# Two slabs of field pairs formed by TensorE transposes, a second pairs buffer, and stacked left-over rows in a two-layer field-interaction kernel

## The edit

Slabs 0 and 1 no longer use spread copies, and slab 1 no longer goes through the scratch: VectorE multiplies the fields with rows on the partitions, TensorE transposes the products, and ScalarE copies them to `pairs` (for slab 0, VectorE copies two of five chunks). `pairs` has two buffers. The left-over rows of two neighbouring slabs are stacked in one tile of 96 rows with their high and low parts, and multiplied in one fp32r matmul a slab. Filter chunks 1 to 3 of the second layer are asked for before the gathers are waited for, and half 0 of slab 0 goes through all its steps ahead of half 1. The leads are set anew.

```diff
+EARLY = 2
 FULL = FIELDS // 2 // SHIFTS
 LAST = FULL
 LAST_FIELDS = FIELDS // 2
 CHUNKS = FULL + 1
-FOLDS = CHUNKS + 1
+PAIR_COLS = FULL * P + LAST_FIELDS
+BLOCKS = 3
+BLOCK_K = BLOCKS * FIELDS
+TWO = 2
+FOLDS = FULL + TWO
...
-    "x0": [29], "pairs": [46, 43, 40, 37, 34], "layer 1": [26, 24, 22, 20, 18], "finish": [12], "low": [11], "sum": [-7],
+    "x0": [29],
+    "pairs": [50, 46, 42, 38, 34], "last high": [31], "last low": [29],
+    "layer 1": [26, 23, 20, 17, 15], "finish": [12], "low": [11], "sum": [-7],
 }
 
 EARLY_LEAD = {
-    1: LEAD | {"pairs": [25, 23, 21, 19, 17], "layer 1": [17, 15, 14, 12, 11], "finish": [8], "low": [7], "sum": [-17]},
-    2: LEAD | {"pairs": [41, 39, 37, 35, 33], "layer 1": [22, 20, 18, 16, 14]},
+    1: LEAD | {"x0": [32], "multiply": [32, 31, 30, 29, 28], "copy": [30, 28, 26, 24, 22],
+               "transpose": [28, 26, 24, 22, 20], "layer 1": [17, 16, 15, 14, 13], "finish": [9], "low": [8],
+               "sum": [-17], "pairs": [], "last high": [], "last low": []},
 }
+LATER_LEAD = LEAD | {"multiply": [], "copy": [], "transpose": []}
...
+VECTOR_COPIES = [1, 3]
+W1_HIGH = [3, 5, 6]
+W1_LOW = [2, 4, 5, 6]
 W1_LOW_BY_VECTOR = W1_LOW[-1]
 W1_LOW_AFTER = 13
 W0_LAST_AT = 3
+W0_HIGH_AT, W0_LOW_AT = 8, 17
 MLP_EARLY = [2, 1, 1]
-W1_EARLY = 1
+W1_FIRST, W1_EARLY = 1, 4
...
+def has_last(n):
+
+    return n >= EARLY and (n - EARLY) % TWO == 0
+
+
+def chunks(n):
+
+    return CHUNKS if has_last(n) else FULL
...
+        def x0_pairs(n, half, t):
+
+            tiles = tiles_of(n, half)
+            count = tiles.stop - tiles.start
+            first = (n * TILES + tiles.start) * 2 * FIELDS
+            row_of = [EARLY * TILES * 2 * FIELDS, P]
+            by_tiles = [2 * FIELDS, count]
+            if t < FULL:
+                one = bass.AP(x0_twice, first, [row_of, by_tiles, [1, FIELDS], [0, SHIFTS]])
+                other = bass.AP(x0_twice, first + SHIFTS * t, [row_of, by_tiles, [1, FIELDS], [1, SHIFTS]])
+                to = turning[:, tiles, t * P:(t + 1) * P].rearrange("p j (m s) -> p j m s", s=SHIFTS)
+            else:
+                one = bass.AP(x0_twice, first, [row_of, by_tiles, [1, LAST_FIELDS]])
+                other = bass.AP(x0_twice, first + LAST_FIELDS, [row_of, by_tiles, [1, LAST_FIELDS]])
+                to = turning[:, tiles, FULL * P:]
+            return to, one, other
...
             def read_last(n):
 
+                two = [0 if n + 1 == SLABS else COLS, TWO]
+                if n + 1 < SLABS:
+                    sp.wait_ge(scratch_written[n + 1], 16 * 2)
                 for to, first in ((base_last, 0), (window_last, LAST_FIELDS)):
-                    sp.dma_start(to[:, n % 2, :], fields(n, first, [row, LAST_FIELDS])).then_inc(last_loaded[n], 16)
-
+                    for block in range(BLOCKS):
+                        sp.dma_start(to[block * FIELDS:(block + 1) * FIELDS, n // TWO % 2, :],
+                                     fields(n, first, two, [row, LAST_FIELDS])).then_inc(last_loaded[n], 16)
+
+            for k in range(W1_FIRST, W1_EARLY):
+                read_w1(k)
             sp.wait_ge(gathered_half[0], 16 * HALF_GATHERS)
             for k in range(W1_EARLY, TILE_STEPS):
-                cols = slice(k * STEP_COLS, (k + 1) * STEP_COLS)
-                sp.dma_start(w1_raw[:, cols], w1_in[:, cols]).then_inc(w1_loaded[k], 16)
-            sp.dma_start(fold_a[:, CHUNKS:, :], fold_a_in[:, CHUNKS:, :]).then_inc(last_fold_loaded, 16)
-            sp.dma_start(fold_b[:, CHUNKS:, :], fold_b_in[:, CHUNKS:, :]).then_inc(last_fold_loaded, 16)
-            for n in range(1, SLABS):
-                write_fields(n)
+                read_w1(k)
+            sp.dma_start(fold_a[:, FULL:, :], fold_a_in[:, FULL:, :]).then_inc(last_fold_loaded, 16)
+            sp.dma_start(fold_b[:, FULL:, :], fold_b_in[:, FULL:, :]).then_inc(last_fold_loaded, 16)
+            sp.dma_start(ones[:], ones_in).then_inc(ones_loaded, 16)
+            for n in range(EARLY, SLABS):
+                if has_last(n):
+                    write_fields(n)
                 read_windows(n)
-                read_last(n)
-                if n == 2:
-                    sp.dma_start(ones[:], ones_in).then_inc(ones_loaded, 16)
+                if has_last(n):
+                    if n + 1 < SLABS:
+                        write_fields(n + 1)
+                    read_last(n)
+                if n == EARLY:
                     sp.dma_start(dense[:], dense_t).then_inc(mlp_loaded, 16)
...
+            def round_last(n):
+                act.wait_ge(pairs_ready, pairs_before(n) + CHUNKS)
+                wait(act, layer1_done, cur1_before(n) if n > EARLY else 0)
+                nc.scalar.activation(pairs_last[:], pairs[0:BLOCK_K, n % 2, LAST, :], ACT.Copy).then_inc(last_high, 1)
+
+            def copy_pairs(n, half, t):
+                act.wait_ge(transposed, turned_before(n) + half * CHUNKS + t + 1)
+                k = P if t < FULL else LAST_FIELDS
+                cols, came = (half_cols(half), landing(half, t)) if n == 0 else (slice(0, COLS), layer1_ps[:])
+                nc.scalar.activation(pairs[0:k, n, t, cols], came[0:k, :], ACT.Copy).then_inc(copied_scalar, 1)
...
             def multiply_pairs(n, i):
                 if i == 0:
                     dve.wait_ge(window_loaded[n], 16 * (FULL + 1))
-                    dve.wait_ge(layer1_done, cur1_before(n))
+                    dve.wait_ge(layer1_done, cur1_before(n - 1))
                 if i < FULL:
-                    nc.vector.tensor_tensor(by_tile(pairs[:, i, :]), by_row(window[:, n % 2, i, :]),
+                    nc.vector.tensor_tensor(by_tile(pairs[:, n % 2, i, :]), by_row(window[:, n % 2, i, :]),
                                             by_row(base[:, n % 2, :]), ALU.mult).then_inc(pairs_ready, 1)
                 else:
-                    dve.wait_ge(last_loaded[n], 16 * 2)
-                    nc.vector.tensor_tensor(by_tile(pairs[0:LAST_FIELDS, LAST, :]), by_row(window_last[:, n % 2, :]),
-                                            by_row(base_last[:, n % 2, :]), ALU.mult).then_inc(pairs_ready, 1)
+                    dve.wait_ge(last_loaded[n], 16 * 2 * BLOCKS)
+                    two = n // TWO % 2
+                    wait(dve, last_low, lasts_before(n))
+                    nc.vector.tensor_tensor(by_tile(pairs[0:BLOCK_K, n % 2, LAST, :]), by_row(window_last[:, two, :]),
+                                            by_row(base_last[:, two, :]), ALU.mult).then_inc(pairs_ready, 1)
+
+            def split_last(n):
+                dve.wait_ge(last_high, lasts_before(n) + 1)
+                low = slice(FIELDS, 2 * FIELDS)
+                nc.vector.tensor_tensor(pairs_last[low, :], pairs[low, n % 2, LAST, :],
+                                        pairs_last[low, :].bitcast(F32), ALU.subtract).then_inc(last_low, 1)
...
+            lowered = 0
+            for half in range(HALVES):
+                for k in range(lowered, W1_LOW[half]):
+                    low_w1(k)
+                lowered = W1_LOW[half]
+                transpose_twice(0, half)
+                for t in range(CHUNKS):
+                    multiply_columns(0, half, t)
+                if half > 0:
+                    split_first(half - 1)
+                for t in VECTOR_COPIES:
+                    copy_first_pairs(half, t)
+            for k in range(lowered, W1_LOW[HALVES]):
                 low_w1(k)
-            for t in range(CHUNKS):
-                multiply_first_pairs(0, t)
-                if t == PAIRS_FIRST - 1:
-                    spread_half(1)
-            for half in range(HALVES):
-                transpose_half(half, x0[:, 0, :, :], x0_ready)
-            for k in range(W1_LOW[0], W1_LOW[1]):
+            split_first(HALVES - 1)
...
+            def transpose_columns(n, half, t):
+
+                pe.wait_ge(multiplied, turned_before(n) + half * CHUNKS + t + 1)
+                if n > 0 and t == 0:
+                    pe.wait_ge(lo_ready, cur1_before(n))
+                elif n > 0:
+                    wait_copied(n, half, t - 1)
+                elif half * CHUNKS + t >= MIX_BANKS:
+                    wait_copied(0, 0, half * CHUNKS + t - MIX_BANKS)
+                tiles = tiles_of(n, half)
+                came = landing(half, t) if n == 0 else layer1_ps[:]
+                k = P if t < FULL else LAST_FIELDS
+                for i in range(tiles.stop - tiles.start):
+                    op = nc.tensor.transpose(came[0:k, i * P:(i + 1) * P],
+                                             turning[:, tiles.start + i, t * P:t * P + k], ident[:])
                 op.then_inc(transposed, 1)
...
             def layer1(n, t):
+                if n < EARLY:
+                    if t == 0:
+                        wait_copied(n, 0, LAST)
+                    k = P if t < FULL else LAST_FIELDS
+                    op = nc.tensor.matmul(layer1_ps[:], filter0(t), pairs[0:k, n, t, :], start=(t == 0), stop=(t == LAST))
```

(144 more changed lines are left out.)

86 lines of the change are left out of this document (45 added, 41 removed).

## What the kernel has to compute

```python
e = stack([tbl_f[ids[:, f]] for f in range(32)], axis=1)   # 1024 x 32 fields x 32
x0, prev, outs = e, e, []
for W in (filter_0, filter_1):                             # 32*32 x 128, 32*128 x 128
    z = einsum('bhd,bmd->bhmd', x0, prev).reshape(b, h * m, d)
    prev = relu(einsum('bpd,pn->bnd', z, W[0]))
    outs.append(prev)
z = sum(concatenate(outs, axis=1), axis=-1)                # 1024 x 256
h = relu(concatenate([z, dense_ctx], 1) @ W_top1 + b_top1)
h = relu(h @ W_top2 + b_top2)
y = h @ W_top3
```

## Where the time went without the edit

| | before |
|---|---|
| time, median of 3 runs | 278.07 us (277.84 to 278.32) |
| the profiled execution's own time | 278.07 us |
| its span, slowest core (core 2) | 276.3 us |
| spans of the eight cores | 269.2 to 276.3 us |
| PE (TensorE matmul) busy | 246.8 us, 89% |
| DVE (VectorE) busy | 197.8 us, 72% |
| ACT (ScalarE) busy | 172.6 us, 62% |
| POOL (GpSimd) busy | 215.9 us, 78% |
| mean granted TensorE clock, by core | 0.944 to 0.975 of full |
| DMA, moved | 15.34 MB |

### Its profile

One profiled execution on the slowest core, in us unless ns is written; L12 is line 12 of the kernel. 1 busy time (PEld: TensorE's weight loads), 2 busy tenths in 40 slices (PEclk: granted clock), 3 DMA queues, 4 the chain that ended last, 5 costly groups with the idle time before them and its releaser, 6 DMA issues.

```text
span 276.3 us, 3918 instructions; the slowest of 8 cores (269.2 to 276.3 us)
## 1 busy us (share of the span) xinstructions
PE 246.8 (89%) x990; PEld 181.1 (66%) x990; DVE 197.8 (72%) x590; ACT 172.6 (62%) x600; POOL 215.9 (78%) x209
## 2 busy tenths in 40 slices
PE   7374986994999989997999799989998999999997
PEld 6252764582766866765668466767676767888885
DVE  0344839738955998399957996599739983969971
ACT  1232780473565974786559565787489747998642
POOL 2771687385879899997999798879787996989840
PEclk9978695998699999999999999999999999999999
DMA  4572773775681760481028301460000000000000
GB/s 135 104 207 46 83 107 47 86 85 185 74 123 37 86 112 21 47 121 42 4 37 133 59 2 10 82 132 0 1 0 2 1 0 1 0 4 1 0 2 0
DMA packets 11185, 15.34 MB, mean 56 GB/s; under 512 B 2329, under 2 KB 4906, under 8 KB 11162
## 3 DMA queue, kind: packets, MB, share of 16 engines
q1 hardware_dynamic: 9850, 13.97, 30.7%
q0 software_dynamic: 1024, 0.53, 1.9%
q10 hardware_dynamic: 288, 0.59, 0.8%
HBM read 14.16 MB, written 0.92 MB: 55 GB/s over the span
## 4 chain that ended last, share of the span: by engine, by line
PE 57%; DMA 12%; DVE 10%; issue 8%; SPq 7%; ACT 4%; POOL 1%; DVEq 0%; POOLq 0%
PE mix L802 16%; PE mix L804 14%; PE mix L803 14%; PE layer_ps L782 8%; DVE prod L663 7%; DMA window<-fields_scratch 6%; ACT prod L522 4%; DMA fields_scratch<-land 3%; SPq L395 2%; DVE pairs L620 2%; SPq L389 2%; DMA ids_sb<-in_ids_t 2%; PE mix L842 1%; DVE cur_lo L638 1%; SPq L400 1%
## 5 line engine op out<-in xcount | busy, mean ns | idle before, releaser
L522 ACT ACTIVATE prod<-mix,x 128x128 f32<-128x128 f32 x560 | 155.6, 381 | 74.1 <-PE mix L804 72.4
L663 DVE SCALAR_TENSOR_TENSOR prod<-mix,x,prod 128x128 f32<-128x128 f32 x464 | 127.5, 338 | 42.6 <-PE mix L804 24.7
L802 PE MATMUL mix<-w_hi,cur_hi 128*128 128x512 f32 x256 | 117.1, 458 | 12.0 <-DVE prod L663 11.1
L804 PE MATMUL mix<-w_hi,cur_lo 128*128 128x512 f32 x256 | 102.3, 400 | 0.0
L803 PE MATMUL mix<-w_lo,cur_hi 128*128 128x512 f32 x256 | 102.2, 399 | 0.0
L802 PEld LDWEIGHTS mix<-w_hi,cur_hi 128*128 128x128 f32 x256 | 49.6, 194 | 40.0 <-DVE prod L663 18.1
L803 PEld LDWEIGHTS mix<-w_lo,cur_hi 128*128 128x128 f32 x256 | 49.7, 194 | 15.2 <-issue 6.8
L804 PEld LDWEIGHTS mix<-w_hi,cur_lo 128*128 128x128 f32 x256 | 49.3, 193 | 11.1
L439 POOL TENSOR_TENSOR part<-part,prod 128x512 f32<-128x512 f32 x43 | 55.1, 1281 | 0.7 <-ACT prod L522 0.6
L439 POOL TENSOR_TENSOR part<-prod 128x512 f32<-128x512 f32 x32 | 41.3, 1291 | 15.0 <-ACT prod L522 14.4
L443 POOL TENSOR_TENSOR part<-part,prod 128x512 f32<-128x512 f32 x31 | 41.9, 1351 | 12.0 <-DVE prod L663 9.4
(11 more groups left out here) (59 smaller groups left out, 99.0 us busy)
## 6 DMA issues: line engine op xcount, KB each, us to landing
window<-fields_scratch SPq DMA_DIRECT2D x28, 256.0 KB, 9.6
prod<-in_w SPq DMA_DIRECT2D x7, 256.0 KB
base<-fields_scratch SPq DMA_DIRECT2D x7, 256.0 KB, 6.2
top<-in_top SPq DMA_DIRECT2D x2, 512.0 KB, 9.1
fields_scratch<-land SPq DMA_DIRECT2D x14, 64.0 KB
land<-in_table,idx POOLq DMA_INDIRECT x32, 4.8
fold_b<-in_fold_b ACTq DMA_DIRECT2D x1, 320.0 KB
fold_a<-in_fold_a SPq DMA_DIRECT2D x1, 320.0 KB
```

Of the source, the lines that this page charges most:

```text
L522: op = nc.scalar.activation(prod[:, tile % PROD_TILES, i, cols], mix[(n * STEPS + s) % MIX_BANKS][:, cols], ACT.Copy, scale=x0[:, n, j, h: ...
L663: nc.vector.scalar_tensor_tensor(so_far, mix[(n * STEPS + s) % MIX_BANKS][:, cols], x0[:, n, j, h:h + 1], so_far, ALU.mult, ALU.add).then_ ...
L802: nc.tensor.matmul(bank[:], hi, w1_hi[:, cols], start=True, stop=False)
L804: nc.tensor.matmul(bank[:], lo, w1_hi[:, cols], start=False, stop=True).then_inc(mix_done, 1)
```

## Forecast, written ahead of the run

TensorE sets the pace from layer 2 on, except where it starves early. 6 + 6.5 + 5 + 4 - 4 = 17.5 us, less about 2 for the stall, gave 278 - 16 = 262 us, between 255 and 271.

## Timing with the edit

Change in run time: -5.1%.

The changed kernel took 264.28 us (median of four runs, 262.39 to 266.46), the kernel before 277.95 us (277.48 to 278.32): a ratio of 0.9486, 95% interval 0.9425 to 0.9548, so 13.7 us less. The profiled execution took 266.46 us, the longest of the four; its slowest core is core 3, with a span of 264.7 us, while the other seven ended at 256.3 to 262.0 us. In the other three the slowest core's span was 260.6 to 263.2 us.

What follows compares the result with a forecast made beforehand.

Steps and rivals of the forecast that it cites:

- Slab 1 and, behind it, slab 2 stop waiting for the scratch, 12.5 us: Slabs 1 and 2: with slab 1 off the scratch, its 6 us go and most of slab 2's 6.5 us.
- The start of layer 2, 5 us: Opening: with half 0 of slab 0 served first, layer 2, at 28.00 us before, starts 5 us earlier.
- The fp32r left-over matmul, 4 us: Left-over matmul, 0.86 us in float32, becomes one fp32r pass: 0.6 us in each of six slabs, near 4 us.
- The waits for the stacked rows, 2 us: Near step 30: slab 2's stacked rows need slab 3's scratch and six transfers, perhaps bringing back 2 to 3 us.
- The transposes, 4 us of TensorE: Slab 1: 20 added transposes of 128 columns, about 0.86 us times five, cost 4 us.
- GpSimd caps the early slabs: GpSimd, busy 27.68 of 30 us in 110 to 140 us, keeps early slabs from running much faster than it.

## Afterwards

### Why the time came out where it was forecast, though not all by the forecast's steps

The kernel took 264.28 us where it took 277.95 us, and the forecast was 262 us (255 to 271). The main cause of the gain is two things of about equal size: slab 1 no longer goes through the scratch in HBM (8.7 us when undone), and the leads (the table that sets in which step each instruction stands) have the pair products and layer-1 matmuls of a slab elsewhere and wider apart (10.8 us when undone). Both were undone in a kernel in which each slab has its own left-over rows in float32. The forecast had the first and not the second. Its total was near because other terms were too high, and that is luck.

- *Slab 1 and, behind it, slab 2 stop waiting for the scratch, 12.5 us.* Right in kind, too large. The rows of the kernel before give about 11.6 us: 3.53 us idle and 5 us at a clock of 0.56 (2.2 us), then 4.1 us idle in 60 to 70 us and 10 us at 0.82 (1.8 us). Putting slab 1 back on the scratch, with slab 2's leads of before and each slab's own left-over rows on both sides, cost 8.7 us (271.84 against 263.14 us), and 8.6 us in the mean of all cores. In 45 to 50 us the clock is 1.00 on six cores after the change, but 0.50 and 0.66 on the two others: slab 2's windows still don't land before about 44 us on any core, and VectorE waited for them for up to 10.2 us on a core that started early.
- *The start of layer 2, 5 us.* Mis-sized, and not carried to the end. In the opening some cores stand still for 5 to 10 us with all engines. On cores without this standstill layer 2 starts at 19.4 to 20.5 us where it was 21.1 to 23.1 us; four cores stand still or hesitate for some microseconds in either kernel and start at 25.6 to 29.5 us (before) and at 23.1 to 30.3 us (after). Cores that started at 28.24 and at 19.39 us reached the final layers at 245.29 and 245.09 us. With the filter asked for late again the kernel took 262.92 us, so the early request is worth nothing. The order of the halves, and the eight transposes more that warm TensorE up (36 in place of 28), were not tried alone.
- *The fp32r left-over matmul, 4 us.* The saving is real and was taken too low, but it doesn't reach the time. TensorE saves 1.0 us a slab, where the forecast had 0.6 us. A float32 chunk takes 0.86 us from start to start, the fp32r matmul 0.23 us. The Trainium skill, "FP8 and Floating Point Precision", section "TensorE Precision Notes", has true float32 as four passes; 0.86 against 0.23 us agrees. The middle slabs are 1.3 us shorter with it (27.5 against 28.9 us). Yet with each slab's own rows back in float32 the kernel took 263.14 us, 1.1 us less, well within the spread of the runs: what stacking gains, its waits take back. This is read from the distances between slabs; no run took the waits away and kept the stacking. With the old leads the same stacking was worth 6.1 us (273.43 against 267.37 us).
- *The waits for the stacked rows, 2 us.* This step failed by its size and by what it left out. The wait was seen for slab 2 (4.14 us on core 3), and missed for slab 6, where slab 7's gathers are issued one to a tile and the rows landed at 180.85 us. Together they are 9.1 us of VectorE waits on the slowest core. Slab 5 to 6 took 31.4 and 30.3 us on the two slowest cores and 26.5 or 26.6 us on the others.
- *The transposes, 4 us of TensorE.* Too high by about half: in the timeline the four transposes of a chunk delay the next matmuls by 0.44 us, 2.2 us for the five chunks. On a core that started early TensorE also waited 2.76 and 1.28 us for VectorE's products to transpose. No run took the transposes out by themselves.
- *GpSimd caps the early slabs.* Not borne out. It went from 27.68 to 29.17 us busy of 30, but on no core of the changed kernel does another engine wait for it between 50 and 245 us. The slabs took 27.5 us with the stacked rows and 28.9 us without them, with GpSimd at 97% both times.
- *What the forecast left out: the leads.* Pair products of a slab stand 4 steps apart in place of 3 (2 for slab 2), layer-1 matmuls 3 in place of 2, and the first products are earlier. With the old leads, all else equal, the kernel took 273.97 us against 263.14 us, 10.8 us more (7.6 us in the mean of all cores), and from slab 2 on the slabs went back to 30.9, 30.8, 29.9 and 28.6 us, within half a microsecond of the kernel before. Whether it is the spacing or the place was not separated. With stacked rows one pairs buffer and the old leads together cost 3.1 us, as less is bunched; that reason is not shown.

The two main causes hang together. With own left-over rows and the new opening, slab 1 by transposes with the old leads is only 4 to 5 us under the kernel before, slab 1 on the scratch with the new leads for slabs 3 to 7 is 6 us under it, and both together are 14.6 us under it. That both undone at once, in the new opening, give 278 us again was not run.

### What to carry to other kernels

Where two engines share a few banks, look at how far apart the extra work stands in each stream, not only at its sum: the same products and matmuls, spread over 16 and 11 steps instead of 12 and 8, were worth about as much as taking a slab's whole trip through HBM away. A second buffer may be worth nothing as a buffer and much as room to place work earlier; test it with the placement held fixed. A high share of busy time doesn't name the bound: GpSimd was at 97% in the middle slabs, and nobody waited for it. Look at who waits for an engine, and whether it is in the chain. Work stacked across two slabs takes on the later slab's waits, and the time goes by the core on which they are longest.

### What the runs showed of the hardware

A VectorE product of one shape, 128x512 float32 from two SBUF operands, took from 0.68 to 3.03 us (median 1.20 us) in the changed kernel, by the view of its line:

```profile
L716 DVE TENSOR_TENSOR pairs<-window,base x24: 678/1204/3034, 44.9 to 203.6; 128x512 f32<-128x512 f32 x24
```

GpSimd's adds ran beside it nearly all the time, and its fold of 128x256 took 0.72 to 1.27 us. The Trainium skill, "SBUF — State Buffer", section "SBUF: two separate sides", has VectorE with two SBUF inputs and a GpSimd operation that reads SBUF exclude each other for a whole instruction; the spread fits that, but no run here took GpSimd away to show it.

In every trace the cores of one half of the chip, mostly, stood still for some 5 to 10 us between 14 and 25 us: cores 0 to 3 before, 0, 1 and 3 after, 5 to 7 in the run with own left-over rows (core 2 after, and core 4 in that run, had waits of 1 to 3 us instead). PE, DVE and ACT stood together, with the releaser given as "remote" or as issue. What it is was not settled; that it changes sides between runs says that it isn't the change's doing.
